# A fused graph network on one core: x turned in 32 by 32 squares by VectorE, lr turned two tiles at once, the diagonal added by GpSimd

## The chip, the cores and the metric

One core of a Trainium2 chip. The time is that of one execution of the program on the device, in microseconds; shown is the median of 3 runs. In the profile TensorE is PE (its weight loads PEld), VectorE is DVE, ScalarE ACT, GpSimd POOL, SyncE SP.

## What is computed

32 graphs of 256 nodes with 128 features, `x` of shape (32, 256, 128), and `adj`, 0 or 1, of shape (32, 256, 256). Two blocks, each with a residual and a LayerNorm:

```
xc   = transpose(x)
h    = relu(bn1(conv1(xc)))                       # 1 tap
conv = transpose(relu(bn2(conv2(h)) + xc))        # 17 taps
s    = x @ w_se.T + b_se                          # 3 columns
dist = |s_n|^2 + |s_m|^2 - 2 s_n . s_m
msg  = relu(x @ w_msg.T + b_msg)
nmp  = (exp(-dist) * adj) @ msg
gru  = GRU cell(input [conv, nmp], state x)       # gates r, z, n
x1   = layernorm(x + gru)
out  = layernorm(x1 + relu(((1 + eps) x1 + adj @ x1) @ W1 + b1) @ W2 + b2)
```

All in float32. Products that need it are made of three matmuls on values split into a part with fewer mantissa bits (`_hi`) and the rest (`_lo`).

## The kernel before

Two graphs form a pair, 512 columns (`T`); there are 16 pairs, and two pairs form a quad, whose 17-tap convolution is computed together as a Winograd-like scheme of 7 points (`point_minus`, `point_plus`, `point_infinite` on TensorE; `v_...`, `conv_pair`, `conv_sum` on VectorE). Features lie on the partitions (`xT`, 128 x 512), nodes on the columns. Every engine runs a program of its own that is written out by hand, and semaphores tie them together. So the order on each engine is the order of the calls in its loop `for i in range(PAIRS - 1)`; step i works on pair i, but turns and convolves x of pair `head(i)` = i + 3 and makes the messages of pair i + 2. Odd steps begin the next quad (`ahead`), even steps finish one. The last pair has code of its own behind the loop (the tail).

In a step, TensorE does in turn: `turn_lr` (the 128 x 128 tiles `lr`, which hold the terms of the distance, are transposed), a point of 15 matmuls, `turn_y` (transposes of yT for the first LayerNorm), `distances`, `turn_x` (4 transposes of x of the head), another point, two x gates, `first_conv`, in even steps `point_plus` once more, `neighbours` (mask times messages, L1483), `aggregate` (adjacency times x1, L1483), gates, `messages`, `gin_out` (L1537).

VectorE does in a step: `state_out` (d L1013, yT L1015), LayerNorm statistics (L1028, L1022, L1034 to L1042), `turn_adj` (32 x 32 transposes of the adjacency, which was loaded as squares, L979), `split_x` (L858), `conv_pair` (L926, L927), `mask` (L987), `adj_diagonal` (L994: adds 1 + eps to the diagonal of the same tile after the mask has used it), convolution work, `new_gate` (u L1005, L1008), `message_out` (s_nat L963, msg_pre L968), `v_second` (L911), `ln2_residual` (L1054).

ScalarE copies x out of PSUM twice (`copy_x`: x_hi L593, xT L594), copies the turned lr (`copy_rows` L626, L627), takes the exponential L632, applies LN1 (`ln1_apply` L698, four copies), makes the ReLU of the first convolution (L605, two), r (L669), n (L675). GpSimd computes the power of LN (`scale_shift` L521 to L525), builds lr (`build_lr` L497 to L515), adds b2 (L530), and d = x - n (L554). SyncE issues the loads: x of pair k goes to one of three tiles `x_nat`, when x of pair k - 3 has been turned; adjacency to one of two.

The y transposes wait for yT (`y_ready`), `neighbours` for the mask (`amask_ready`) and in even steps also for the ReLU of the first convolution (`h1_ready`), because the two use the same PSUM bank:

```
pe.wait_ge(msg_ready, i + 1)
pe.wait_ge(amask_ready, i + 1)
if i % 2 == 0 and head(i) is not None:
    pe.wait_ge(h1_ready, head(i) + 1)
```

Of the kernel before, what the change touches and what calls it, by code (L numbers as in the profile page):

```python
# [4 lines left out]
F32 = mybir.dt.float32  # L5
# [8 lines left out]
def build_program(nc, x, adj, w_se, b_se, conv1_w, bn1_g, bn1_b, bn1_m, bn1_v, conv2_w, bn2_g, bn2_b, bn2_m,  # L14
# [30 lines left out]
    SQ = 32  # L45
    assert D == P and M == P and HID == 2 * P and TAPS == 17 and PAIRS % 2 == 0 and PAIRS >= 6
# [37 lines left out]
    x_pairs = x.rearrange("(i b) (m p) d -> i m b p d", b=BP, p=2)  # L84

# [4 lines left out]
    with ExitStack() as ctx:  # L90
# [41 lines left out]
        bmsg_row = sb("bmsg_row", [P, D])  # L132
        bse_row = sb("bse_row", [P, 3])
# [6 lines left out]
        x_nat = [sb(f"x_nat{k}", [P, BP, 2, D]) for k in range(NAT_RING)]  # L140
# [15 lines left out]
        msg_pre = sb("msg_pre", [P, TILES, D])  # L156
        msg = [sb(f"msg{k}", [P, TILES, D]) for k in range(2)]
        s_nat = sb("s_nat", [P, TILES, 3])
        s_sq = sb("s_sq", [P, TILES, 3])
        lr = sb("lr", [P, TILES, P], F32R)  # L160
# [126 lines left out]

        x_ready = sem("x_ready")
        s_ready = sem("s_ready")
# [3 lines left out]
        adj_diag_ready = sem("adj_diag_ready")  # L293
# [33 lines left out]
        x1b_ready = sem("x1b_ready")  # L327
        tail_rstd = sem("tail_rstd")
# [63 lines left out]

        def turn_bank(k):
            return {1: GNH, 2: GR}.get(k, A1)
# [15 lines left out]
        def _(sp):  # L410
            def load_x(k):
                if k >= NAT_RING:
                    sp.wait_ge(x_turned, k - NAT_RING + 1)
                sp.dma_start(x_nat[k % NAT_RING][:], x_pairs[k]).then_inc(x_loaded[k % NAT_RING], 16)
# [46 lines left out]
        def _(pool):  # L461
# [14 lines left out]
            for dst, vector in ((bse_row, b_se), (bmsg_row, b_msg), (b2_row, b2), (eps_col, eps)):  # L476
                pool.dma_start(dst[:], vector.partition_broadcast(P)).then_inc(rows_loaded, 16)

            pool.memset(lr[:].bitcast(F32), 0.0).then_inc(consts_ready, 1)
            pool.wait_ge(consts_ready, 2)  # L480
            pool.memset(lr[:, :, 18:24].bitcast(F32), 1.0).then_inc(consts_ready, 1)
            pool.memset(lr[:, :, S_PAD + 12:S_PAD + 18].bitcast(F32), 1.0).then_inc(consts_ready, 1)
            pool.wait_ge(consts_ready, 4)
# [7 lines left out]
            def build_lr(k):  # L491
# [4 lines left out]
                pool.wait_ge(s_ready, k + 1)  # L496
                pool.tensor_tensor(s_sq[:], s_nat[:], s_nat[:], ALU.mult)  # L497
                pool.tensor_tensor(lr[:, :, 12:15], s_nat[:], s_nat[:], ALU.mult)
                pool.tensor_copy(hi, s_nat[:]).then_inc(s_hi_ready, 1)

                pool.wait_ge(s_hi_ready, k + 1)
                pool.tensor_tensor(lo, s_nat[:], hi.bitcast(F32), ALU.subtract)
# [29 lines left out]

            pool.wait_ge(rows_loaded, 16 * 4)
# [34 lines left out]
            tail_scale(TAIL_LN1_WHOLE, WHOLE)  # L568
            pool.wait_ge(y2_ready, PAIRS - 2)
# [12 lines left out]
        def _(act):  # L582
# [7 lines left out]
            def copy_x(k):  # L590
                bank = turn_bank(k)
# [16 lines left out]
            def shift_x(k):  # L608

                act.wait_ge(xT_ready, k + 1)  # L610
# [5 lines left out]
            def relu_msg(k):  # L616
# [3 lines left out]
                act.activation(msg[k % 2][:], msg_pre[:], ACT.Relu).then_inc(msg_ready, 1)  # L620

            def copy_rows(i):
# [3 lines left out]
                act.activation(left[:], ps[0:S_ROWS, GNH, :], ACT.Copy)  # L626
                act.activation(right[:], ps[S_PAD:S_PAD + S_ROWS, GNH, :], ACT.Copy).then_inc(rows_ready, 1)  # L627
# [139 lines left out]
            for i in range(PAIRS - 1):  # L767
# [86 lines left out]
        def _(dve):  # L854
            def split_x(k):

                dve.wait_ge(xT_ready, k + 1)
                dve.tensor_tensor(x_lo[k % RING][:], ps[:, turn_bank(k), :], x_hi[k % RING][:].bitcast(F32),  # L858
                                  ALU.subtract).then_inc(x_ready, 1)
# [855 lines left out]
```

## Time and profile before

| | |
|---|---|
| median of 3 runs | 416.21 us (416.19 to 416.26) |
| the profiled execution's own time | 416.19 us |
| its span | 414.4 us |
| mean granted clock of TensorE | 0.996 |
| busy, TensorE matmul | 392.8 us (95%) |
| busy, VectorE | 347.0 us (84%) |
| busy, ScalarE | 251.8 us (61%) |
| busy, GpSimd | 132.0 us (32%) |
| DMA | 19.47 MB, mean 47 GB/s |

The span is that of the instructions in the profile; the rest of the execution's time lies around it. Matmuls are pipelined, and their shown durations overlap: the pace is read from starts, or from the chain of waits, where each piece has only the time by which it moves the chain on. A row of a timeline gives start, duration, engine, line, operation, output and inputs, how many were merged (x4), and in brackets the idle time just before it with what ended it. The chain of waits is the chain of work that ended last, followed back.

### The profile page before, as it was taken

The numbers are of one execution on the slowest core, as the hardware profiler recorded it, in microseconds if no ns is written. First come the engines' busy times: TensorE is split into PE (matmuls) and PEld (weight loads), VectorE is DVE, ScalarE is ACT, GpSimd is POOL, SyncE is SP. The second block draws the span as 40 slices with busy tenths as digits, with TensorE's granted clock in tenths as the row PEclk, the third lists the DMA queues.
The fourth block names the chain that finished last, engine by engine and source line by source line (L and its number), as shares of the span: only waits on it lengthen the run. The fifth ranks groups of instructions, "written<-read, shape, count | busy, mean of one in ns | idle before, by whom it ended". The sixth has DMA issues, their size and how long they took to land.

```text
span 414.4 us, 7015 instructions
## 1 busy us (share of the span) xinstructions
PE 392.8 (95%) x2382; PEld 343.9 (83%) x2382; DVE 347.0 (84%) x761; ACT 251.8 (61%) x479; POOL 132.0 (32%) x306
## 2 busy tenths in 40 slices
PE   6999978999999999999999999999999999999784
PEld 6899767888888898888888898888889888888553
DVE  6799978698969989698969989698969988695886
ACT  2566366567675667557675768556765766547253
POOL 5132021251415123241414214241514315270224
PEclk9999999999999999999999999999999999999998
DMA  8802002030301203030301203020110202000001
GB/s 231 215 26 69 9 20 59 2 77 27 76 27 49 55 2 97 5 78 25 78 27 36 67 2 77 27 51 28 33 44 1 70 8 52 25 4 25 2 25 51
DMA packets 44361, 19.47 MB, mean 47 GB/s; under 512 B 34547, under 2 KB 44166, under 8 KB 44198
## 3 DMA queue, kind: packets, MB, share of 16 engines
q1 hardware_dynamic: 44030, 17.77, 16.2%
q10 hardware_dynamic: 168, 1.12, 0.8%
q0 software_dynamic: 128, 0.13, 0.3%
q8 instruction: 19, 0.31, 0.3%
q14 instruction: 16, 0.13, 0.1%
HBM read 14.82 MB, written 4.19 MB: 46 GB/s over the span
## 4 chain that ended last, share of the span: by engine, by line
PE 63%; DVE 21%; ACT 5%; issue 4%; POOL 4%; DMA 1%; POOLq 0%; DVEq 0%; ACTq 0%
PE ps L1483 13%; PE ps L1278 11%; PE ps L1280 11%; PE ps L1279 11%; PE ps L1537 4%; POOL d L554 3%; DVE adjT L979 2%; PE ps L1526 2%; PE ps L1417 2%; PE ps L1524 2%; PE ps L1525 2%; DVE st L1022 1%; DMA late<-in_L_gnn_conv_w_dram 1%; DVE st L1028 1%; DVE yT L1015 1%
## 5 line engine op out<-in xcount | busy, mean ns | idle before, releaser
L1278 PE MATMUL ps<-v_hi,w_hi 128*128 128x256 f32 x272 | 81.7, 301 | 1.9 <-DVE v_lo L911 1.7
L1279 PE MATMUL ps<-v_lo,w_hi 128*128 128x256 f32 x272 | 77.5, 285 | 0.0
L1280 PE MATMUL ps<-v_hi,w_lo 128*128 128x256 f32 x272 | 77.4, 284 | 0.0
L554 POOL TENSOR_TENSOR d<-xT,n_t 128x512 f32<-128x512 f32 x15 | 22.8, 1523 | 107.5 <-ACT n_t L675 107.5
L1278 PEld LDWEIGHTS ps<-v_hi,w_hi 128*128 128x128 f32 x272 | 51.3, 189 | 3.8 <-DVE v_lo L911 1.9
L1279 PEld LDWEIGHTS ps<-v_lo,w_hi 128*128 128x128 f32 x272 | 51.4, 189 | 0.8
L1280 PEld LDWEIGHTS ps<-v_hi,w_lo 128*128 128x128 f32 x272 | 51.4, 189 | 0.0
L530 POOL TENSOR_TENSOR late<-x,b_row 128x512 f32<-128x512 f32 x14 | 18.2, 1302 | 74.4 <-DVE v_t L877 51.6
L1483 PE MATMUL ps<-amask,msg 128*128 128x256 f32 x128 | 30.8, 384 | 3.3 <-issue 2.4
L939 DVE SCALAR_TENSOR_TENSOR yc<-m_pm,ls,yc 128x512 f32<-128x512 f32 x48 | 33.8, 747 | 0.0
L1537 PE MATMUL ps<-gin,hidden 128*128 128x128 f32 x256 | 31.5, 276 | 0.6 <-ACT hidden L716 0.4
L1483 PE MATMUL ps<-adjT,x 128*128 128x256 f32 x128 | 30.4, 380 | 0.9 <-DVE x L1210 0.9
L1537 PEld LDWEIGHTS ps<-gin,hidden 128*128 128x128 f32 x256 | 30.0, 192 | 1.3 <-ACT hidden L849 0.6
L1005 DVE SCALAR_TENSOR_TENSOR u<-r_t,ghn 128x512 f32<-128x512 f32 x15 | 10.4, 692 | 24.7 <-ACT r_t L669 24.7
L1483 PEld LDWEIGHTS ps<-amask,msg 128*128 128x128 f32 x128 | 23.1, 190 | 9.0 <-issue 6.5
L632 ACT ACTIVATE ps<-ps 128x1024 f32<-128x1024 f32 x16 | 16.1, 1008 | 21.9 <-PE ps L1447 21.9
L643 ACT ACTIVATE v_hi<-v_t 128x552 fp32r<-128x552 f32 (+1 forms) x32 | 19.6, 612 | 15.7 <-DVE v_t L877 15.0
L1483 PEld LDWEIGHTS ps<-adjT,x 128*128 128x128 f32 x128 | 24.1, 190 | 4.7 <-DVE x L1210 1.0
L911 DVE TENSOR_TENSOR v_lo<-v_t,v_hi 128x552 fp32r<-128x552 f32 (+1 forms) x32 | 21.2, 662 | 5.6 <-ACT v_hi L643 5.4
L724 ACT ACTIVATE late<-late,shift,rstd 128x128 f32<-128x128 f32 x60 | 24.6, 488 | 1.1 <-POOL shift L525 1.1
L523 POOL TENSOR_TENSOR rstd<-var,minus_half 128x8 f32<-128x8 f32 (+1 forms) x16 | 24.5, 1530 | 0.0
L669 ACT ACTIVATE r_t<-ps,b_rs 128x512 f32<-128x512 f32 x15 | 10.3, 690 | 23.2 <-PE ps L1280 23.2
(202 smaller groups left out, 1067.9 us busy)
## 6 DMA issues: line engine op xcount, KB each, us to landing
adj_sq<-in_adj_dram SPq DMA_DIRECT2D x64, 128.0 KB, 2.8
x_nat<-in_x_dram SPq DMA_DIRECT2D x16, 256.0 KB, 2.7
out_dram<-late SPq DMA_DIRECT2D x15, 256.0 KB, 2.2
late<-in_L_gnn_conv_w_dram ACTq DMA_DIRECT2D x1, 1088.0 KB, 5.6
ih_nat<-in_L_gnn_w_ih_dram SPq DMA_DIRECT2D x1, 384.0 KB, 4.0
gin<-in_L_gnn_W_dram SPq DMA_DIRECT2D x2, 128.0 KB, 3.3
out_dram<-late SPq DMA_DIRECT2D x2, 128.0 KB, 1.7
hh_nat<-in_L_gnn_w_hh_dram SPq DMA_DIRECT2D x1, 192.0 KB, 8.0
```

Of the source, the lines that this page charges most:

```text
L523: pool.tensor_tensor(rstd[:, slots], var[:, slots], minus_half[:, slots], ALU.pow).then_inc(ln_rstd, 1)
L530: pool.tensor_tensor(x1b, x1[:], b2_row[:].unsqueeze(1).to_broadcast([P, TILES, D]), ALU.add)\
L554: pool.tensor_tensor(d[:], xT[i % T_RING][:], n_t[:], ALU.subtract).then_inc(d_ready, 1)
L643: act.activation(v_hi[:, vs, :], v_t[:, vs, :], ACT.Copy).then_inc(v_hi_ready, 1)
L724: ins = act.activation(out_tile(i)[:, t, :], y2[:, t, :], ACT.Identity, bias=shift[:, TILES + t:TILES + t + 1], scale=rstd[:, TILES + t:TI ...
L911: dve.tensor_tensor(v_lo[:, vs, :], v_t[:, vs, :], v_hi[:, vs, :].bitcast(F32), ALU.subtract)\
L939: ins = dve.scalar_tensor_tensor(sums(q, p1), pm, ls[:, p1, a:a + 1], sums(q, p1), ALU.mult, ALU.add)
L1278: pe.matmul(dst, w_hi[:, block_, :], moving_hi, start=start, stop=False)
L1279: pe.matmul(dst, w_hi[:, block_, :], moving_lo, start=False, stop=False)
L1280: return pe.matmul(dst, w_lo[:, block_, :], moving_hi, start=False, stop=stop)
L1483: ins = pe.matmul(ps[:, bank, k * N:(k + 1) * N].rearrange("c (p n) -> c p n", p=2), stationary[:, 2 * k + t, :], columns, start=(t == 0), ...
L1537: ins = pe.matmul(ps[:, bank, t * P:(t + 1) * P], hidden[:, h, t * P:(t + 1) * P], gin2[:, h, :], start=(h == 0), stop=(h == 1))
```

## The change

1. From pair 4 on (`NATURAL` = 4), x is loaded as 32 x 32 squares, with 4 transfers of 64 KB in runs of 128 bytes instead of one in runs of 512, and VectorE transposes the squares into xT (`turn_x` on VectorE, one instruction of 128 x 512), at the end of the step before the one in which TensorE did it, between `message_out` or `v_second` and `ln2_residual`. TensorE has no `turn_x` for these pairs. ScalarE makes x_hi out of xT with one copy instead of two copies out of PSUM, and does it before the exponential; VectorE's `split_x` reads xT in SBUF, not PSUM.
2. lr has 64 columns for each tile instead of 128, so one transpose turns two tiles: 2 for a pair instead of 4. ScalarE copies the rows in 4 pieces of 24 x 256 instead of 2 of 24 x 512.
3. s and the message are one addition on VectorE (528 columns), and GpSimd reads s out of `msg_pre`.
4. `adj_diagonal` is GpSimd's, behind d of the step and after yT of it (`y_ready`); in the tail, behind the first power.
5. `turn_adj` of even pairs (from pair 2 on) and of the last one is done in the step before, just ahead of `new_gate`. Odd pairs keep their place.
6. `aggregate` and TensorE's `turn_x` wait for other semaphores, as their PSUM bank is shared less.

The core of the diff (semaphores, tile names and the setup of constants left out):

```diff
+    NATURAL = AHEAD + 1
+    x_squares = x.rearrange("(i b) (r n p) (k c) -> i k n p (b r) c", b=BP, n=SQ, p=2, c=SQ)
...
             def load_x(k):
...
+                if k < NATURAL:
+                    sp.dma_start(tile[:].rearrange("m (b p d) -> m b p d", b=BP, p=2), x_pairs[k]).then_inc(loaded, 16)
+                else:
+                    for at in range(P // SQ):
+                        dst = tile[at * SQ:(at + 1) * SQ].rearrange("n (p r c) -> n p r c", p=2, c=SQ)
+                        sp.dma_start(dst, x_squares[k, at]).then_inc(loaded, 16)
...
# GpSimd
+            def adj_diagonal(i):
+                pool.wait_ge(amask_ready, i + 1)
+                at = adjT[i % 2][:].rearrange("c t (p b m) -> c (t p) b m", p=2, b=BP)[:, 0:4:3]
+                pool.tensor_tensor(at, at, diag[:].unsqueeze(1).unsqueeze(1).to_broadcast([P, 2, BP, P]), ALU.add)\
+                    .then_inc(adj_diag_ready, 1)
...
                 pool.tensor_tensor(d[:], xT[i % T_RING][:], n_t[:], ALU.subtract).then_inc(d_ready, 1)
+                pool.wait_ge(y_ready, i + 1)
+                if i == 0:
+                    pool.wait_ge(eps_ready, 1)
+                adj_diagonal(i)
...
             tail_scale(TAIL_LN1_WHOLE, WHOLE)
+            adj_diagonal(PAIRS - 1)
...
# ScalarE
             def copy_x(k):
+                if k >= NATURAL:
+                    act.wait_ge(x_squared, k - NATURAL + 1)
+                    act.activation(x_hi[k % RING][:], xT[k % T_RING][:], ACT.Copy).then_inc(x_hi_ready, 1)
+                    return
...
-                act.activation(left[:], ps[0:S_ROWS, GNH, :], ACT.Copy)
-                act.activation(right[:], ps[S_PAD:S_PAD + S_ROWS, GNH, :], ACT.Copy).then_inc(rows_ready, 1)
+                for n, tile in enumerate((left, right)):
+                    for t in range(2):
+                        at = (2 * t + n) * S_PAD
+                        ins = act.activation(tile[:].rearrange("s (k t m) -> s t k m", k=BP, t=2)[:, t],
+                                             ps[at:at + S_ROWS, GNH, 0:BP * P].rearrange("s (k m) -> s k m", k=BP),
+                                             ACT.Copy)
+                ins.then_inc(rows_ready, 1)
...
+                elif head(i) is not None:
+                    copy_x(head(i))
                 exponential(i)
...
# VectorE
+            def turn_x(k):
+                dve.wait_ge(x_loaded[k % NAT_RING], 16 * x_transfers(k))
+                squares = x_in[k % NAT_RING][:].rearrange("n (p b r) -> n b p r", p=2, b=BP)
+                dve.transpose(xT[k % T_RING][:].rearrange("c (b p r) -> c b p r", b=BP, p=2), squares).then_inc(x_squared, 1)
...
-                turn_adj(i)
+                if i == 0 or not even:
+                    turn_adj(i)
...
                 mask(i)
-                adj_diagonal(i)
...
+                if not even or i == PAIRS - 2:
+                    turn_adj(i + 1)
                 new_gate(i)
...
                 if ahead is not None:
                     v_second(ahead, 2)
+                if i + 1 < PAIRS and head(i + 1) is not None:
+                    turn_x(head(i + 1))
                 if i >= 1:
                     ln2_residual(i)
...
             last = PAIRS - 1
             conv_second(last)
-            turn_adj(last)
             state_out(last - 1)
...
# TensorE
-                for t in range(TILES):
-                    ins = pe.transpose(ps[:, GNH, t * P:(t + 1) * P], lr[:, t, :].bitcast(F32), ident[:])
+                for k in range(BP):
+                    two_tiles = lr[:].bitcast(F32).rearrange("c (k t) f -> c k (t f)", k=BP)[:, k, :]
+                    ins = pe.transpose(ps[:, GNH, k * P:(k + 1) * P], two_tiles, ident[:])
...
-                if head(i) is not None:
+                if head(i) is not None and head(i) < NATURAL:
                     turn_x(head(i))
```

How the rows stand on VectorE at the end of step 1, an odd one, from the gate's convolution values to yT. Before (`L1005` and `L1008` are `new_gate`, `L1054` the residual of LN2):

```order
L877 SCALAR_TENSOR_TENSOR v_t<-ev 128x276
L1005 SCALAR_TENSOR_TENSOR u<-r_t,ghn 128x512
L1008 SCALAR_TENSOR_TENSOR u<-u,ps 128x512
L963 TENSOR_TENSOR s_nat<-ps,bse_row 128x12
L968 TENSOR_TENSOR msg_pre<-ps,bmsg_row 128x512
L911 TENSOR_TENSOR v_lo<-v_t,v_hi 128x552
L1054 TENSOR_TENSOR late<-ps,late 128x512
L1013 SCALAR_TENSOR_TENSOR d<-z_t,d 128x512
L1015 SCALAR_TENSOR_TENSOR yT<-xT,d 128x512
```

And now:

```order
L935 SCALAR_TENSOR_TENSOR v_t<-ev 128x276
L1035 STREAM_TRANSPOSE adjT<-adj_sq 128x1024
L1053 SCALAR_TENSOR_TENSOR u<-r_t,ghn 128x512
L1056 SCALAR_TENSOR_TENSOR u<-u,ps 128x512
L1024 TENSOR_TENSOR msg_pre<-ps,msg_row 128x528
L969 TENSOR_TENSOR v_lo<-v_t,v_hi 128x552
L906 STREAM_TRANSPOSE xT<-x_in 128x512
L1102 TENSOR_TENSOR late<-ps,late 128x512
L1061 SCALAR_TENSOR_TENSOR d<-z_t,d 128x512
L1063 SCALAR_TENSOR_TENSOR yT<-xT,d 128x512
```

The adjacency transpose of pair 2 has come in ahead of `new_gate`, the x transpose ahead of the residual, and s_nat is gone.

VectorE in step 2, an even one, from the last small operation of LN1 (`var`) to the first convolution operation behind the mask. Before:

```order
L1042 SCALAR_TENSOR_TENSOR var<-sq,var 128x8
L979 STREAM_TRANSPOSE adjT<-adj_sq 128x1024
L858 TENSOR_TENSOR x_lo<-ps,x_hi 128x512
L926 SCALAR_TENSOR_TENSOR m_pm<-m_minus,ps 128x4x64
L927 SCALAR_TENSOR_TENSOR m_pm<-ps,m_minus 128x4x64
L987 TENSOR_TENSOR amask<-ps,adjT 128x1024
L994 TENSOR_TENSOR adjT<-adjT,diag 128x2x256
L903 SCALAR_TENSOR_TENSOR v_t<-g 128x276
```

And now:

```order
L1090 SCALAR_TENSOR_TENSOR var<-sq,var 128x8
L916 TENSOR_TENSOR x_lo<-xT,x_hi 128x512
L984 SCALAR_TENSOR_TENSOR m_pm<-m_minus,ps 128x4x64
L985 SCALAR_TENSOR_TENSOR m_pm<-ps,m_minus 128x4x64
L1043 TENSOR_TENSOR amask<-ps,adjT 128x1024
L961 SCALAR_TENSOR_TENSOR v_t<-g 128x276
```

The adjacency transpose and the diagonal are gone from here, and x_lo reads xT where it read PSUM.

GpSimd from the addition of b2 in step 1 to LN1 of step 2. Before:

```order
L530 TENSOR_TENSOR late<-x,b_row 128x512
L554 TENSOR_TENSOR d<-xT,n_t 128x512
L521 TENSOR_TENSOR neg_mean<-mean,minus_half 128x8
L523 TENSOR_TENSOR rstd<-var,minus_half 128x8
L525 TENSOR_TENSOR shift<-neg_mean,rstd 128x8
```

And now:

```order
L556 TENSOR_TENSOR late<-x,b_row 128x512
L586 TENSOR_TENSOR d<-xT,n_t 128x512
L562 TENSOR_TENSOR adjT<-adjT,diag 128x2x256
L547 TENSOR_TENSOR neg_mean<-mean,minus_half 128x8
L549 TENSOR_TENSOR rstd<-var,minus_half 128x8
L551 TENSOR_TENSOR shift<-neg_mean,rstd 128x8
```

The diagonal stands between d and LN1's small operations.

## Rows read from the trace of the kernel before

**Rows 1.** Windows: busy time per engine (instructions), clock, DMA share, GB/s, us 241 to 288.
```profile
241.00:288.00 47.00, 46.52 (x287) 40.98 (x286) 40.23 (x87) 31.09 (x60) 15.47 (x34) 1.00 0.16 40
```

**Rows 2.** Chain of waits, odd step, TensorE: start, us, what.
```profile
244.34 0.44 PE ps L1435 x4
...
247.77 0.59 PE ps L1375 x4
...
252.43 3.69 PE ps L1483 x16
```

**Rows 3.** Timeline, odd step, VectorE: start, us, instruction, idle time and its releaser.
```profile
244.38 0.69 DVE L1054 TENSOR_TENSOR late<-ps,late 128x512 f32<-128x512 f32 x1 [0.56 <-PE ps L1537]
...
245.70 0.69 DVE L1015 SCALAR_TENSOR_TENSOR yT<-xT,d 128x512 f32<-128x512 f32 x1
...
249.88 0.65 DVE L858 TENSOR_TENSOR x_lo<-ps,x_hi 128x512 fp32r<-128x512 f32 x1
...
251.12 1.21 DVE L987 TENSOR_TENSOR amask<-ps,adjT 128x1024 f32<-128x1024 f32 x1
```

**Rows 4.** Timeline, step 13, TensorE: the products with the mask.
```profile
345.84 1.97 PE L1483 MATMUL ps<-amask,msg 128*128 128x256 f32 x8 [0.69 <-issue]
```

**Rows 5.** Timeline, even step, all engines, us 269 to 278.
```profile
269.29 0.42 PEld L1500 LDWEIGHTS ps<-ident,yT 128*128 128x128 f32 x4 [0.30 <-DVE yT L1015]
...
271.56 1.24 DVE L979 STREAM_TRANSPOSE adjT<-adj_sq 128x1024 f32<-128x1024 f32 x1
...
271.72 1.65 POOL L523 TENSOR_TENSOR rstd<-var,minus_half 128x8 f32<-128x8 f32 x1
...
274.42 1.50 ACT L698 ACTIVATE x<-ps,shift,rstd 128x128 f32<-128x128 f32 x4
...
274.66 0.47 PE L1399 MATMUL ps<-x_hi,conv_hi 128*128 128x512 f32 x1 [0.23 <-ACT m_minus L649]
...
275.79 1.06 ACT L605 ACTIVATE hs<-ps,bn_shift,bn_scale 128x256 f32<-128x256 f32 x2
...
277.27 1.89 PE L1483 MATMUL ps<-amask,msg 128*128 128x256 f32 x8
```

**Rows 6.** Timeline, step 14, TensorE: y transposes, and the `point_plus` before the products.
```profile
362.71 0.66 PE L1500 MATMUL ps<-ident,yT 128*128 128x128 f32 x4
...
367.30 0.28 PE L1278 MATMUL ps<-v_hi,w_hi 128*128 128x256 f32 x1
```

**Rows 7.** Timeline, end of an odd step, us 263 to 268.
```profile
263.59 0.69 DVE L1005 SCALAR_TENSOR_TENSOR u<-r_t,ghn 128x512 f32<-128x512 f32 x1 [2.65 <-ACT r_t L669]
...
265.85 0.72 DVE L911 TENSOR_TENSOR v_lo<-v_t,v_hi 128x552 fp32r<-128x552 f32 x1
...
265.90 1.81 POOL L554 TENSOR_TENSOR d<-xT,n_t 128x512 f32<-128x512 f32 x1 [3.61 <-ACT n_t L675]
...
267.39 0.59 ACT L626 ACTIVATE left<-ps 24x512 fp32r<-24x512 f32 x1 [0.79 <-PE ps L1435]
```

**Rows 8.** Groups by line: count, busy us, mean ns, idle before.
```profile
L530 POOL TENSOR_TENSOR late<-x,b_row 128x512 f32<-128x512 f32 x14 | 18.2, 1302 | 74.4 <-DVE v_t L877 51.6 <-DVE ev L885 22.8
...
L994 DVE TENSOR_TENSOR adjT<-adjT,diag 128x512 f32<-128x512 f32 x16 | 11.2, 702 | 0.6
...
L963 DVE TENSOR_TENSOR s_nat<-ps,bse_row 128x12 f32<-128x12 f32 x16 | 2.7, 166 | 0.7
```

**Rows 9.** Timeline, tail, us 384 to 397.
```profile
384.42 1.23 DVE L979 STREAM_TRANSPOSE adjT<-adj_sq 128x1024 f32<-128x1024 f32 x1
...
387.10 0.63 PE L1500 MATMUL ps<-ident,yT 128*128 128x128 f32 x4 [1.38 <-DVE yT L1015]
...
395.45 1.02 POOL L523 TENSOR_TENSOR rstd<-var,minus_half 128x4 f32<-128x4 f32 x1
...
395.75 0.43 DVE L1234 SCALAR_TENSOR_TENSOR u<-r_t,ghn 128x256 f32<-128x256 f32 x1 [0.37 <-ACT r_t L681]
```

**Rows 10.** DMA issues: size of each and median us to landing.
```profile
adj_sq<-in_adj_dram SPq DMA_DIRECT2D x64, 128.0 KB, 2.8
```

More of the change, by code:

```diff
@@ L131, in build_program @@
         eps1 = sb("eps1", [P, 1])
[L132 to L133 removed]
+        msg_row = sb("msg_row", [P, SW])
+        bmsg_row, bse_row = msg_row[:, 0:P], msg_row[:, P:P + 3]
         b2_row = sb("b2_row", [P, D])
@@ L138, in build_program @@
         zeros = sb("zeros", [P, TILES, 6])
-        x_nat = [sb(f"x_nat{k}", [P, BP, 2, D]) for k in range(NAT_RING)]
+        x_in = [sb(f"x_in{k}", [P, T]) for k in range(NAT_RING)]
         adj_sq = [sb(f"adj_sq{k}", [P, BP * 2 * N]) for k in range(2)]
@@ L390, in build_program, with wait_xT, x_transfers @@
         STEPS = 6
+        def wait_xT(engine, k):
+            if k < NATURAL:
+                engine.wait_ge(xT_ready, k + 1)
+            else:
+                engine.wait_ge(x_squared, k - NATURAL + 1)
+        def x_transfers(k):
+            return sum(1 if j < NATURAL else P // SQ for j in range(k % NAT_RING, k + 1, NAT_RING))
         def turn_bank(k):
@@ L411, in load_x @@
             def load_x(k):
-                if k >= NAT_RING:
-                    sp.wait_ge(x_turned, k - NAT_RING + 1)
-                sp.dma_start(x_nat[k % NAT_RING][:], x_pairs[k]).then_inc(x_loaded[k % NAT_RING], 16)
+                before = k - NAT_RING
+                if before >= NATURAL:
+                    sp.wait_ge(x_squared, before - NATURAL + 1)
+                elif before >= 0:
+                    sp.wait_ge(x_turned, before + 1)
+                tile, loaded = x_in[k % NAT_RING], x_loaded[k % NAT_RING]
+                if k < NATURAL:
+                    sp.dma_start(tile[:].rearrange("m (b p d) -> m b p d", b=BP, p=2), x_pairs[k]).then_inc(loaded, 16)
+                else:
+                    for at in range(P // SQ):
+                        dst = tile[at * SQ:(at + 1) * SQ].rearrange("n (p r c) -> n p r c", p=2, c=SQ)
+                        sp.dma_start(dst, x_squares[k, at]).then_inc(loaded, 16)
             def load_adj(i):
@@ L1219, in _ @@
             mask(last)
-            adj_diagonal(last)
             dve.wait_ge(agg_done, last - 1)
@@ L1371, in turn_x @@
                     pe.wait_ge(x_ready, k)
-                    if k - AHEAD >= 2:
-                        pe.wait_ge(y2_ready, k - AHEAD - 1)
                 for t in range(TILES):
-                    ins = pe.transpose(ps[:, turn_bank(k), t * P:(t + 1) * P], x_nat[k % NAT_RING][:, t // 2, t % 2, :],
+                    ins = pe.transpose(ps[:, turn_bank(k), t * P:(t + 1) * P], x_in[k % NAT_RING][:, t * P:(t + 1) * P],
                                        ident[:])
@@ L1511, in aggregate @@
                 if bank == A1:
-                    if head(i + 1) is not None:
-                        pe.wait_ge(x_ready, head(i + 1) + 1)
-                    elif i >= 1:
+                    if i == 0:
+                        pe.wait_ge(x_ready, NATURAL)
+                    else:
                         pe.wait_ge(y2_ready, i)
```

64 lines of the change are left out of this document (30 added, 34 removed).

## The prediction

> **What bounds the kernel now.** I first read busy time by stretch. In one steady stretch of 47 us (two pairs of graphs, one odd and one even step) TensorE is busy for 46.52 us, VectorE for 40.23, ScalarE for 31.09 and GpSimd for 15.47 at a granted clock of 1.00 [rows 1]. So TensorE is nearly full, and each transpose taken from it seems to be a gain. Whether it is one is read from the places where TensorE waits for VectorE, and there are two for each step: the transposes of y (`turn_y`), which wait for `state_out`, and the products with the mask (`neighbours`), which wait for `mask`.
>
> In an odd step, the chain of waits has the turning of lr at 0.44 us and that of x at 0.59, and the neighbour products start at 252.43 [rows 2]. VectorE's timeline shows `ln2_residual` starting at 244.38 after 0.56 of idle time, released by the output matmuls, then yT, which ends at 246.39 (245.70 + 0.69), the x split at 249.88, and the mask from 251.12 to 252.33 [rows 3]. It has no idle time from 244.38 to there, `conv_pair` between split and mask included. The products start 0.10 after the mask. So in an odd step TensorE's work and VectorE's chain are of the same length: 6.04 us from the end of yT to the products. Step 13 confirms it: it has no x left to turn, and there the products wait 0.69 [rows 4].
>
> An even step is different. The y transposes start at 269.29 after a wait of 0.30; on VectorE the adjacency transpose follows at 271.56 and holds up the x split and `conv_pair` behind it; the first convolution on TensorE starts at 274.66, after 0.23 of waiting for a copy that waits for that pair; the products start at 277.27 [rows 5]. From transposes to products: 7.98 us. In step 14, which has neither x nor first convolution, TensorE needs 4.59 from the y transposes to the last point before that place (362.71 to 367.30) [rows 6].
>
> **The change part by part.** The sum is made against the profiled execution: 416.19 us, of which 414.4 is the span. The median of the runs is 416.21, so the same number serves.
>
> 1. *x turned by VectorE, pairs 4 to 15 (12 of them).* TensorE loses 4 transposes each, 0.59 us by the chain [rows 2]. VectorE gains a 128x512 transpose; its 128x1024 one takes 1.24 [rows 5], so between 0.62 (half) and 1.24 (all of it fixed); 12 columns take 0.17 [rows 8], nearly all of it fixed, so (1.24 − 0.16) / 2 + 0.16 = 0.70, of which some 0.05 lies beside the neighbour: I take 0.65. It stands between `message_out` (odd: behind `v_second`) and `ln2_residual`, in front of which VectorE idles for 0.56 where an even step ends [rows 3]. Where an odd one ends, `v_lo` is done at 266.57; 0.65 and the residual's 0.69 lead to 267.9, less what point 5 saves, and `state_out` waits there for GpSimd's d until 267.71 anyway [rows 7]. What sticks out is 0 to 0.1: I take 0.
>
> 2. *Odd steps.* The 0.59 comes off TensorE before the products, but the mask is not earlier: adjacency transpose, x split, pair and mask keep their order. Gain 0; the wait before the products grows to some 0.7 or 0.8.
>
> 3. *Even steps 2 to 12, six of them: the adjacency transpose has moved to the step before.* There VectorE idles 2.65 us in front of `new_gate` [rows 7], so its 1.24 is hidden. In the even step VectorE is done with the pair about 1.2 earlier, TensorE is 0.59 shorter, and by step 14's measure the first convolution can start 4.59 after the y transposes, at 273.88 instead of 274.66. Then come its three matmuls and the 15 of `point_plus`, 277.27 − 274.66 = 2.61 us, so 276.5. But these products also wait for ScalarE's two ReLU copies of the convolution, which follow the four LN1 copies: start 274.42, ReLUs at 275.79, end 276.85 [rows 5]. The LN1 copies need GpSimd's power (271.72, 1.65 us) and 0.28 of small work behind it. In the new order the x split stands where the adjacency transpose stood, and reads both operands from SBUF (xT is no longer in PSUM). In this trace such a VectorE operation holds up GpSimd: d takes 1.81 beside `v_lo` at 265.85 [rows 7], where the like GpSimd operation has a mean of 1.30 [rows 8]. So I let the power start when the split ends, at about 272.25: shift at 274.2, LN1 copies 274.22, ReLUs 275.6 to 276.65, products 276.7. That is 0.57 earlier than 277.27. Were the power not held up, it is TensorE's 276.5 less a few hundredths: 0.8. And if copies and conv hardly move, 0.3. Six steps: 3.4, between 1.8 and 5.0.
>
> 4. *lr turned two tiles at once.* 2 transposes instead of 4, 0.22 us [rows 2], in all 16 steps, but 15 matmuls later the y transposes wait for yT in both kinds of step, and yT hangs on gin_out and d, not on this. Gain 0 but in step 14 (0.2, where nothing waits behind it). ScalarE copies the rows in 4 pieces of 24x256 where it had 2 of 24x512 at 0.59 [rows 7]: between 1.18 and 2.36 in all, I take 1.5, as half the columns should take somewhat over half the time. In an odd step the copies can start at about 244.6 and the distances come behind yT and its transposes at about 247.0, so even 2.36 is covered, and in an even step there is more room.
>
> 5. *s and message in one addition.* VectorE saves a small operation of 0.17 [rows 8], about half of which lies beside its neighbour: 0.08 in its queue. In odd steps `v_lo` and with it the end of its hold on d come 0.07 earlier: 7 times, 0.5. Between 0 and 0.6.
>
> 6. *Diagonal added by GpSimd.* VectorE loses 0.70 behind the mask [rows 8], where it isn't late except in step 0; there I count 0.2 (0 to 0.7). GpSimd gets 1.30 [rows 8] after yT; VectorE's statistics, with one SBUF operand, run beside it, and LN1's small operations come 1.6 after yT. Covered by 0.3; if it isn't, LN1 is late by the rest.
>
> 7. *Tail.* The last adjacency transpose stands between `conv_second` and the last `state_out`, at 384.42, and TensorE waits 1.38 for that yT [rows 9]. Moved into step 14's wait, it gives back 1.2 (1.0 to 1.4).
>
> Sum: 3.4 + 0.2 + 0.5 + 0.2 + 1.2 = 5.5 us; 416.2 − 5.5 = **410.7**. With all low ends, 1.8 + 1.0 = 2.8, it is 413.4, with all high ones, 5.0 + 0.2 + 0.6 + 0.7 + 1.4 = 7.9, 408.3.
>
> **A rule against the row.** GpSimd's power runs from 395.45 to 396.47, and VectorE's u with two SBUF operands starts at 395.75, inside it, and takes 0.43 [rows 9]; so the power does not keep VectorE out. The Trainium skill, page "SBUF — State Buffer", section "Who interferes with whom", says that whichever of the two issues first has the shared pair for the whole instruction and the other fully blocks. On d beside v_lo (1.81 for 1.30) the trace agrees; on the power it does not. By the rule the sum would be that of rival B.
>
> **The rivals.**
> A. *TensorE alone bounds it.* Then every transpose removed counts: 12 x 0.59 + 16 x 0.22 + 1.2 = 11.8, so 404.4. For it: 46.52 of 47 us busy. Against it: step 13 waits 0.69 for the mask with no x to turn [rows 4], and yT is waited for. Only a part of it could come true, if VectorE's chain in odd steps shortened.
>
> B. *The power blocks the x split in odd steps.* The split there comes at 249.88 behind the adjacency transpose, while the power, started with that transpose, runs until some 250.5. If it must wait for it, 0.65 is added to mask and products, six times, 3.9: 414.6. Against it: u at 395.75 [rows 9]. This is what the rule just cited would do.
>
> C. *Slower: the x transpose and GpSimd's d exclude each other.* d starts 1.3 us long at an even step's end while the new transpose comes up 0.4 later; if it waits, `ln2_residual`, `state_out` and the y transposes are late by 0.85. In odd steps d, already behind `v_lo`, would wait for the transpose too: 0.6 more. That is 1.45 for two steps, six times: 8.7 against a gain of 5.5, so 419.4. It decides from 0.9 us for two steps on. Against it: the adjacency transpose, which like this one reads a single SBUF operand, runs beside GpSimd's power at 271.72, and neither is stretched: the power's 1.65 for 8 columns fits the 1.02 that it takes for 4 in the tail, with no transpose beside it [rows 5, 9].
>
> D. *The x squares land late.* Four transfers with 128-byte runs for each pair instead of one. The adjacency's, twice as large each, land in 2.8 us [rows 10], and there are over 20 us for it. If VectorE had to wait 2 us each time: 24, 435.
>
> **How the numbers follow.** Forecast 0.77, A (or a good part of it) 0.07, B 0.06, C 0.05, D 0.01, and 0.04 for what I haven't seen, which I put to no change. The range takes the forecast's own ends, 408.3 to 413.4, rather a little wider at the low end for a part of A: 407.8 to 413.4; it leaves out 0.2. About 0.2% (0.8 us) is what can be told from no change: faster 0.90, same 0.04, slower 0.06.
>
> **What would show it.** Per pair of steps the period falls from 47.0 to 46.3 or 46.4. In odd steps the products wait 0.7 to 0.9 for the mask, more than now, and the length from yT to products stays 6.0. In even steps it falls from 7.98 to 7.4, with the power starting only behind the x split. The x transpose takes 0.70 or a little less and d is no longer than before. The forecast is wrong if the odd steps become shorter (A), if the x split of odd steps starts more than 0.2 after the adjacency transpose (B), or if yT comes later after the output matmuls than 2.05 us (C).

## The result, and the profile after

The changed kernel takes 414.34 us (median of 6 runs, 412.16 to 414.78) beside 416.20 for the kernel before on the same chip: ratio 0.9946, 95% interval 0.9924 to 0.9968. So it is faster, by 1.9 us and not by the 5.5 of the forecast; 414.34 lies above the range. The runs spread over 2.6 us where those of before lay within 0.2, and the mean granted clock differs between them: 0.999 in the profiled run (412.16 us, span 410.3), 0.994 at 413.33, 0.990 at 414.3 to 414.8.

The profiled execution did nearly what was forecast for the steady part. One stretch of 47 us in the view by windows (its length, the busy times of PE, PEld, DVE, ACT and POOL with instruction counts, then clock, DMA share, GB/s):

```profile
248.00:295.00 47.00, 46.03 (x280) 40.46 (x279) 40.64 (x85) 31.06 (x62) 20.46 (x37) 1.00 0.14 35
```

TensorE has 0.5 us less and GpSimd 5 us more than in [rows 1]. The odd step, VectorE, GpSimd and the products on TensorE:

```profile
242.08 1.28 POOL L586 TENSOR_TENSOR d<-xT,n_t 128x512 f32<-128x512 f32 x1 [9.08 <-ACT n_t L722]
...
242.42 0.70 DVE L906 STREAM_TRANSPOSE xT<-x_in 128x512 f32<-128x512 f32 x1
...
244.44 0.69 DVE L1063 SCALAR_TENSOR_TENSOR yT<-xT,d 128x512 f32<-128x512 f32 x1
...
247.62 1.65 POOL L549 TENSOR_TENSOR rstd<-var,minus_half 128x8 f32<-128x8 f32 x1
...
248.63 0.65 DVE L916 TENSOR_TENSOR x_lo<-xT,x_hi 128x512 fp32r<-128x512 f32 x1
...
249.86 1.21 DVE L1043 TENSOR_TENSOR amask<-ps,adjT 128x1024 f32<-128x1024 f32 x1
...
251.18 1.97 PE L1532 MATMUL ps<-amask,msg 128*128 128x256 f32 x8 [0.56 <-issue]
```

The products of the same step in the kernel before:

```profile
252.43 1.97 PE L1483 MATMUL ps<-amask,msg 128*128 128x256 f32 x8 [0.17 <-issue]
```

From the end of yT (245.13) to the products: 6.05 us, where [rows 2, 3] give 6.04. The lost x transposes turned into a longer wait of the products (0.56 for 0.17; the forecast had 0.7 to 0.9). The x split starts 1.17 after the adjacency transpose (1.16 before) and inside the power, and neither is stretched: rival B did not come. So it is chance that the measured 414.3 lies close to B's 414.6. GpSimd's d beside the new x transpose takes 1.28, no more than before (behind `v_lo` it takes 1.75 for 1.81), and yT ends 2.05 us after the output matmuls, as before: rival C did not come either.

The even step:

```profile
267.98 0.66 PE L1549 MATMUL ps<-ident,yT 128*128 128x128 f32 x4 [0.25 <-DVE yT L1063]
...
270.25 0.71 DVE L916 TENSOR_TENSOR x_lo<-xT,x_hi 128x512 fp32r<-128x512 f32 x1
...
270.42 2.05 POOL L549 TENSOR_TENSOR rstd<-var,minus_half 128x8 f32<-128x8 f32 x1
...
274.18 1.06 ACT L647 ACTIVATE hs<-ps,bn_shift,bn_scale 128x256 f32<-128x256 f32 x2
```

The products follow at 275.38: 7.40 us from the y transposes, where [rows 5] give 7.98; this is as forecast. The power, which started 0.17 after the split, took 0.40 more than in the odd step.

Two things had not been forecast. First, the start was late: the second x landed late in this one execution, and TensorE waited for it and later for lr:

```profile
10.95 0.66 PE L1423 MATMUL ps<-ident,x_in 128*128 128x128 f32 x4 [0.59 <-DMA x_in<-in_x_dram]
...
24.77 0.44 PE L1484 MATMUL ps<-ident,lr 128*128 128x128 f32 x2 [0.89 <-POOL lr L541]
```

Second, the other five runs were longer still, at a lower mean clock, and there was no profile of them. So what made the kernel's gain small seemed to lie outside the steady steps. That set the first question for the experiments.

### The profile page after: what moved, and what is told of

It reads as the page before. It is cut to its first block, busy times and chain, and to the rows that moved or that the text cites. A ratio compares the mean times of both kernels' runs of the same rounds, so it can differ in the third digit from the quotient of the medians.

```text
span 410.3 us, 6925 instructions
## 1 busy us (share of the span) xinstructions
PE 385.7 (94%) x2302; PEld 337.3 (82%) x2302; DVE 343.6 (84%) x741; ACT 252.8 (62%) x499; POOL 165.7 (40%) x323
## 3 DMA queue, kind: packets, MB, share of 16 engines
q10 hardware_dynamic: 168, 1.12, 0.9%
## 4 chain that ended last, share of the span: by engine, by line
PE 67%; DVE 17%; issue 7%; ACT 3%; DMA 2%; POOL 2%; SPq 1%; DVEq 0%; POOLq 0%
PE ps L1532 14%; PE ps L1329 13%; PE ps L1331 12%; PE ps L1330 12%; DVE yT L1063 2%; PE ps L1549 2%; DVE d L1061 2%; PE ps L1496 2%; DMA x_in<-in_x_dram 2%; PE ps L1465 2%; DVE xT L906 2%; DVE late L1102 2%; DVE v_lo L969 2%; PE ps L1575 1%; PE ps L1573 1%
## 5 line engine op out<-in xcount | busy, mean ns | idle before, releaser
L556 POOL TENSOR_TENSOR late<-x,b_row 128x512 f32<-128x512 f32 x14 | 18.1, 1290 | 55.6 <-DVE v_t L935 51.3
L562 POOL TENSOR_TENSOR adjT<-adjT,diag 128x512 f32<-128x512 f32 x16 | 20.3, 1270 | 26.1 <-DVE yT L1063 25.9
L745 ACT ACTIVATE x<-ps,shift,rstd 128x128 f32<-128x128 f32 x56 | 21.1, 458 | 15.5 <-POOL shift L551 15.5
L549 POOL TENSOR_TENSOR rstd<-var,minus_half 128x8 f32<-128x8 f32 (+1 forms) x16 | 27.2, 1702 | 0.0
```

What stands on the lines that cost most here:

```text
L549: pool.tensor_tensor(rstd[:, slots], var[:, slots], minus_half[:, slots], ALU.pow).then_inc(ln_rstd, 1)
L562: pool.tensor_tensor(at, at, diag[:].unsqueeze(1).unsqueeze(1).to_broadcast([P, 2, BP, P]), ALU.add)\
L745: ins = act.activation(x1[:, t, :], ps[:, bank, t * P:(t + 1) * P], ACT.Identity, bias=shift[:, t:t + 1], scale=rstd[:, t:t + 1])
```

## The experiments

The theory: the steps were costed well, and the missing 3 us are TensorE's clock, which falls somewhere. Rivals: the steady part is worth less than its trace says, or the gain goes into the start (late transfers, late lr). The runs of one kernel fall into clusters. "Level" below is the time of the shortest cluster, whose runs have no fall in the clock but for the last microseconds (in the profile of the kernel before the clock is 0.93 in us 408 to 412, behind nearly all of TensorE's work, and 1.00 in every 4 us ahead of that). Medians mix the clusters.

### e1: the changed kernel again

> The changed kernel once more, untouched, for a second profile. Its profiled run took 412.16 us at a mean granted clock of 0.999, its other five runs 413.3 to 414.8 at 0.990 to 0.994. If the clock is what makes them longer, a profile at 0.990 shows some 5 us more at the low level in one place, and the run is 1.5 to 2.5 us longer there, with the steady period still 46.4. If the late start (the second x lands at 10.9 us, the step-1 neighbour products 1.3 later than before) is a chance of one execution, it is gone in the new profile; if it belongs to the kernel, it stands at 65.5 again.

Measured: 411.23, 412.79, 412.91, 413.11, 414.17, 414.29. The profiled one is 414.29, at 0.989. TensorE in the view by windows, from 52 us on:

```profile
52.00:56.00 4.00, 2.09 (x16) 1.85 (x16) 3.74 (x7) 2.70 (x5) 1.20 (x1) 0.95 0.00 0
56.00:60.00 4.00, 4.00 (x24) 4.00 (x23) 1.39 (x2) 2.19 (x6) 1.38 (x2) 0.63 0.42 68
60.00:64.00 4.00, 2.78 (x16) 1.87 (x14) 3.40 (x13) 1.54 (x2) 1.87 (x4) 1.00 0.00 0
64.00:68.00 4.00, 3.12 (x8) 2.29 (x9) 3.24 (x7) 3.10 (x7) 2.52 (x12) 0.73 0.58 133
```

The third number from the end is the granted clock: twice it falls to the low one of its two levels (1.2 GHz for 2.4), each time behind a stretch in which TensorE is busy for only half or two thirds of the time (2.09 of the 4 us in which the first fall begins, 2.78 of the 4 ahead of the second). The instructions there show where it begins:

```profile
54.67 0.39 PE L1329 MATMUL ps<-v_hi,w_hi 128*128 128x256 f32 x1 [1.91 <-DVE v_lo L969]
...
55.26 0.29 PE L1330 MATMUL ps<-v_lo,w_hi 128*128 128x256 f32 x1
...
57.57 0.41 PE L1330 MATMUL ps<-v_lo,w_hi 128*128 128x256 f32 x1
...
63.96 0.50 PE L1447 MATMUL ps<-x_hi,conv_hi 128*128 128x512 f32 x1 [1.22 <-DVE x_lo L916]
...
65.81 3.65 PE L1532 MATMUL ps<-amask,msg 128*128 128x256 f32 x8 [0.88 <-DVE amask L1043]
```

The matmuls start 0.122 us apart until 55.6, then 0.213 until 58.85, then 0.122 again: 3.2 us at the low level, in which 15 matmuls lose 1.4 us. The like happens again over the neighbour products (3.65 for 1.97). Two such losses make the distance from 411.2 to 414.3, one that to 412.8. The period, the time for a pair of steps, is 46.4, and the second x was turned at 9.78, so its late landing was chance. Lr still was late: it was turned at 23.50, where the kernel before had 22.70.

The kernel before, run 29 times beside these, now had a second cluster too, 1.6 us up: 20 runs at 416.0 to 416.4, 9 at 417.8 to 417.9, none higher. There is no profile of one of the 9.

### e2, e3, e4: which part brings the steady gain

e2 has, in the kernel before, only this of the change:

```diff
-                turn_adj(i)
+                if i == 0 or not even:
+                    turn_adj(i)
...
+                if not even or i == PAIRS - 2:
+                    turn_adj(i + 1)
                 new_gate(i)
...
             conv_second(last)
-            turn_adj(last)
```

> The kernel before with one part of the change alone: the adjacency transpose of even steps and of the last step is done a step earlier. By the forecast's mechanism the even steps give what TensorE lets them, with 0.59 of x transposes still on it: the products 0.2 earlier (277.08 for 277.27), 1.2 in six steps, and the tail 1.2: 413.8, period 46.8. If the x transposes do not matter at all in even steps, 0.57 each: 411.6, period 46.4. If the adjacency transpose was hidden anyway, only the tail: 415.0, period 47.0.

e3 takes just this back out of the changed kernel.

> The changed kernel with the adjacency transposes back in their old places, all else as changed. By the forecast's mechanism nothing of the steady gain is left, since VectorE's chain ends last in both kinds of step: period 47.0, tail 1.2 longer: 416.8 at a clock of 0.999. If TensorE's lost transposes gave the gain, the period stays at 46.4 and only the tail is longer: 413.4.

e4 is the changed kernel with `NATURAL = PAIRS`: TensorE turns every x, ScalarE copies it from PSUM, and the old waits are back.

> The changed kernel with x turned by TensorE in all 16 pairs, as before, all else as changed. By the forecast's mechanism even steps lose 0.2 to 0.6 each of their 0.57 (TensorE has 0.59 more), odd steps nothing: period 46.6 to 47.0, 413.5 to 415.5. If the x transposes on TensorE never counted, period 46.4 and 412.2. If the late start comes from the transfers of x in squares, it is gone here: step-1 neighbour products at 64.2; if from the merged s and message or from chance, it stays.

Measured, with the distances between the starts of the neighbour products of successive steps read from the traces (steps that hold a low stretch left out):

| | level, us | even products after odd ones | odd after even | step 14 to 15 |
|---|---|---|---|---|
| before | 416.2 | 24.85 | 22.12 to 22.33 | 21.40 |
| e2, only adjacency moved | 415.1 | 24.85 | 22.13 to 22.31 | 20.28 |
| e3, all but that | 415.6 | 24.80 | 22.13 | 21.19 |
| e4, all but x by VectorE | 414.1 | 24.79 | 22.13 | 20.05 |
| changed | 411.2 | 24.21 | 22.20 | 20.06 |

So e2 is the third case of its expectation, e4 the first of its own, and e3 has the period expected for VectorE's chain (46.94). Its level is 1.2 below the expected 416.8, mostly because the expectation started from 412.16, the run with the late x: from the level of the changed kernel, 411.2, e3 is 4.4 away where 4.6 were expected. Against the kernel before, each kind of step is some 0.05 shorter in e3, and the tail 0.5 with its end. The 0.64 us of the even step needs both parts; each alone brings 0 to 0.06. e4's even step shows why (ScalarE's copy of x from PSUM, then VectorE's split; e2 has the same wait of 1.04):

```profile
273.55 0.60 ACT L636 ACTIVATE xT<-ps 128x512 f32<-128x512 f32 x1
...
274.19 0.69 DVE L915 TENSOR_TENSOR x_lo<-ps,x_hi 128x512 fp32r<-128x512 f32 x1 [1.04 <-ACT xT L636]
```

With the adjacency transpose out of the way, VectorE idles for 1.04 us until ScalarE has copied the x that TensorE turned. The kernel before had shown this copy in the step of [rows 5]:

```profile
272.05 0.61 ACT L594 ACTIVATE xT<-ps 128x512 f32<-128x512 f32 x1
```

It ends at 272.66, the adjacency transpose there at 272.80, and the split starts at 272.73. So two ways lead to the split (y transposes, distances, x transposes, exponential, two copies; or the statistics and the adjacency transpose), and neither was longer by more than 0.14 us: removing one gives nothing. The step 14 to 15 column is the tail: 1.12 by the adjacency transpose alone.

e4 still has the late lr (23.98 with x turned at 10.26), so neither the squares of x nor turning them on VectorE is its cause. And e3 and e4 have low stretches in 9 runs of 12 each, e2 in 3.

### e5, e6, e7: is it the clock

e5 is the changed kernel with something to do for TensorE in the three waits, transposes of the identity (e6: only the first 14 of them; e7: the kernel before with the first 14 and the last 6):

```diff
                     turn_lr(i)
+                if i == 1:
+                    for _ in range(14):
+                        pe.transpose(ps[:, A1, 0:P], ident[:], ident[:])
...
                 x_gates(i)
+                if i == 1:
+                    for _ in range(9):
+                        pe.transpose(ps[:, A1, 0:P], ident[:], ident[:])
...
+                if i == 1:
+                    for _ in range(6):
+                        pe.transpose(ps[:, A1, 0:P], ident[:], ident[:])
                 neighbours(i)
```

> The changed kernel with 29 more transposes of the identity, which nobody reads, in TensorE's two longest waits of the start: 14 in front of the points of step 1 (idle 1.91 us there), 9 in front of its first convolution (1.22) and 6 in front of its neighbour products (0.88). If low-clock stretches of 3 us behind these waits, 1.6 us each, are what separates 411.2 from 412.8 and 414.3 us, all runs lie at 411.2 to 411.6 with a clock of 0.996 or more. If the clock falls by chance, whatever TensorE does there, the runs spread over 411.2 to 414.5 as before.

> The same with the 14 of the first wait alone. If each low stretch belongs to the wait ahead of it, the one at 55.6 us is gone and the one at 64.7 still comes in part of the runs: 411.3 and 412.9, none at 414.3. If the first wait decides for both, all runs are at 411.3.

> The kernel before with 14 and 6 such transposes at the first and the last of these places. Its runs on one chip were at 416.2 (20 of 29) and at 417.9 (9 of 29). By the clock theory all are at 416.2 now, none at 417.9. By chance as a cause, a third are at 417.9 again.

Measured: e5 411.11 to 411.28 (4 runs), ratio 0.9866 (0.9843 to 0.9889); e6 411.22, 411.31, 411.50, 412.53, 412.57; e7 416.02 to 416.39 in 12 runs of 12, while before beside it had 6 of 17 at 417.7 to 417.9. Two of the four windows shown for e1, now of e5, then the later one of e6's 412.57:

```profile
52.00:56.00 4.00, 3.63 (x32) 3.40 (x31) 3.82 (x7) 2.63 (x5) 1.12 (x1) 1.00 0.00 0
...
64.00:68.00 4.00, 3.78 (x19) 3.19 (x18) 3.14 (x6) 2.81 (x6) 1.19 (x4) 1.00 0.46 105
```

```profile
64.00:68.00 4.00, 3.70 (x9) 2.96 (x10) 2.41 (x5) 1.67 (x5) 1.06 (x4) 0.57 0.43 98
```

29 transposes that nobody reads take 3 us off the runs that had two low stretches, as the stretches go. With the first wait filled only the second low stretch is left: each belongs to the wait ahead of it. That is what was expected of all three.

### e8: s apart again

e5 with s added by its own small operation ahead of the message, as in the kernel before.

> The changed kernel with the 29 transposes, and with s added by an operation of its own ahead of the message, as before. By the theory that build_lr of pair 0 is late (lr turned at 23.50 instead of 22.6) because s comes with the large addition and VectorE's next operations hold GpSimd up, lr is turned at 22.6 and the first neighbour products come 0.3 to 0.4 earlier; the steady period stays 46.4, since the small operation has room. 0.2 to 0.4 less than with the transposes alone: 410.9 to 411.2. By the forecast's point 5 the small operation costs 0.5 in odd steps: 411.7.

Measured: 410.92 to 411.05 (4 runs), ratio 0.9861 (0.9834 to 0.9887), between the two times expected, and both effects are there. Lr is turned at 22.62 where e5 had 23.70, the first products are at 41.81 for 42.29, and the period is 46.48 for 46.41. So merging s into the message saves 0.07 for each pair of steps and costs 0.5 at the start, since `build_lr` begins a whole addition later, among VectorE's next operations.

### e9, e10: does TensorE set the steady steps

e5 with four more transposes of the identity where those of x stood, behind the wait for the PSUM bank that those had, in odd steps 3 to 11 (e9) or in even steps 2 to 12 (e10).

> The kernel of e5 (changed, with the 29 transposes in the start, 411.2 us) with four more transposes of the identity where the four of x once stood, in odd steps 3 to 11, five of them. By the forecast's point 2 TensorE's length does not decide there, as its products wait 0.55 for the mask: the wait shrinks to 0.17, the period stays 46.4, 411.2. If TensorE decides, 0.53 a step: 413.8.

> The same with the four in even steps 2 to 12, six of them. In the trace of e5 TensorE waits for nothing from the y transposes (266.88) to the products (274.28) of an even step, while the ReLU copies that these wait for end at 274.13. If TensorE decides, 0.53 a step less at most a few hundredths: 414.0 to 414.4, period 46.9. If, as the forecast's point 3 has it, GpSimd's power and the copies behind it decide, 0.1 to 0.4 a step: 411.8 to 413.5.

Measured: e9 411.16, period 46.42, as expected of VectorE's chain. e10 411.32 (411.08 to 411.67), period 46.48, below both ranges expected: even products come 0.13 later after odd ones, 0.06 of which the next step gives back, for 0.42 us of work. In the even step the durations shown for merged matmuls had hidden TensorE's slack. In e9 the last matmul of `point_plus`, at a pace of 0.122, and the products, which wait for the ReLU copies, are these:

```profile
273.85 0.28 PE L1331 MATMUL ps<-v_hi,w_lo 128*128 128x256 f32 x1
274.24 1.97 PE L1532 MATMUL ps<-amask,msg 128*128 128x256 f32 x8
```

So 0.27 us are free between them. The 0.42 us of e10 fill this gap, and the rest is about the 0.13. In neither kind of step of the changed kernel does TensorE's length decide, full as it looks, though in the even one it is within 0.3 us of it: rival A is out.

### e11, e12: why the change makes the clock fall

e11 is the changed kernel with, in step 1 alone, 2 transposes behind those of lr and 4 where those of x had stood. e12 is the kernel before with only lr turned two tiles at once.

> The changed kernel, in step 1 alone, with as many transposes of the identity as the change took from TensorE there: 2 behind those of lr and 4 where those of x stood. If it is this lost work that lets the clock fall, the runs are at 411.2 and, in a third, at 412.8, as with the kernel before, and none has two low stretches. If the change lets it fall for another reason (later lr, longer copies), most runs are at 412.8 and 414.3.

> The kernel before with lr turned two tiles at once, and nothing else. No step of it should be shorter: 416.0 to 416.2 where the clock holds, and the four copies of the rows are covered. With 0.22 us less work for TensorE in front of the first long wait, more runs than 16 in 52 should show the low stretch: half or more at 417.9, some at 419.5. If the x transposes alone matter for the clock, a third as before.

(The kernel before had 15 such runs of 52 by then, not 16, and 18 of 63 where the expectation of e14 has 19.) Low-clock stretches of all runs, told by their time and mean clock:

| kernel | runs | none | one | two |
|---|---|---|---|---|
| before | 80 | 60 | 20 | 0 |
| changed (with e1 and e14) | 18 | 2 | 9 | 7 |
| e2 | 12 | 9 | 2 | 1 |
| e3 / e4 | 24 | 6 | 10 | 8 |
| e12, before with lr in two | 12 | 5 | 5 | 2 |
| e11, six transposes back | 4 | 4 | 0 | 0 |
| e6, 14 in the first wait | 5 | 3 | 2 | 0 |
| e5, e8, e9, e10, e13: all three waits filled | 21 | 21 | 0 | 0 |
| e7, before with two waits filled | 12 | 12 | 0 | 0 |

e12's level is 415.9, so turning lr in two makes no step longer; between the products of steps 14 and 15 it brings 0.21 us (21.19 for 21.40). But it has low stretches in 7 runs of 12 (before: 3 of 17 on the same chip, 20 of 80 in all), and so a median of 417.42 (ratio 1.0016, 0.9998 to 1.0034). In e12 TensorE loses two of the four transposes ahead of the first wait, 0.22 us, and the wait grows from 1.68 to 1.89. With so few runs chance could make such a difference about 3 times in 100, and e12 has ScalarE's four copies as well, so alone it is weak evidence.

e11 is stronger: six transposes put back, and none of 4 runs has a low stretch, where 16 of 18 runs of the changed kernel had. All four have a clock of 0.999 and spans of 409.2 to 409.4 us, that of the level. Three of their times (411.62, 412.22, 412.32; the fourth is 411.15) are up to 1.1 us higher only by time outside the span. The first profile, 412.16, is another case: its span is 410.3, from the late x. The chip is not the cause either: e13 below and e14 ran on the same one, five runs without a low stretch and six with.

The window of the first wait in four profiles, before, e11, e12 and e14:

```profile
52.00:56.00 4.00, 2.32 (x20) 2.08 (x19) 3.04 (x7) 2.79 (x5) 1.29 (x1) 1.00 0.00 0
52.00:56.00 4.00, 2.32 (x20) 2.09 (x19) 3.79 (x7) 2.65 (x5) 1.15 (x1) 1.00 0.01 2
52.00:56.00 4.00, 2.11 (x13) 1.87 (x12) 2.99 (x7) 2.90 (x6) 1.28 (x1) 0.83 0.00 0
52.00:56.00 4.00, 2.10 (x15) 1.87 (x14) 3.90 (x8) 2.51 (x5) 1.00 (x1) 0.89 0.00 0
```

In the profile of e3 TensorE is busy for 2.10 us of this window too, at a clock of 1.00. So e14 and e3 are equally busy there, and the clock falls in one and not in the other: the lost work makes a fall more frequent and does not decide it for one execution.

### e13 and e14

e13 is e8 with this:

```diff
-                if i == 0 or not even:
+                if i < 2:
                     turn_adj(i)
...
                     conv_out_infinite(q)
+                    if i >= 2 and i + 1 < PAIRS - 1:
+                        turn_adj(i + 1)
                     conv_second(i)
```

> The kernel of e8 (411.0 us) with the adjacency transposes of odd steps 3 to 13 done a step earlier too, in front of the subtraction of the last convolution in even steps, where VectorE idles 0.70 us. By the forecast's point 2 VectorE's chain from yT to the mask sets the odd steps: it is 1.16 shorter, and TensorE, whose products wait 0.55, becomes the bound: 0.5 a step less, six steps, 3.0 in all: 408.0, or 408.0 to 410.0 if the 0.5 us by which VectorE reaches u later in even steps comes back as a later yT. If GpSimd's power (246.31 to 247.96) and ScalarE's copies behind it decide in odd steps, nothing: 411.0.

> The changed kernel a third time, to count its low-clock stretches against those of e11 (none in 4 runs with a clock of 0.999) and of the kernel before (one in 19 of 63 runs, never two). By the theory that six transposes of step 1 make the difference, 10 runs in 12 of it had one or two, so here again most runs lie at 412.8 and 414.3, and few at 411.2.

Measured: e13 408.75 to 408.91 (5 runs), ratio 0.9814 (0.9796 to 0.9832): faster than both kernels. e14: 412.63 to 414.62, clocks 0.990 to 0.995, none at the level; its profile has one low stretch, at the same place as e1's first. In e13 the odd step's VectorE and products:

```profile
241.80 0.69 DVE L1066 SCALAR_TENSOR_TENSOR yT<-xT,d 128x512 f32<-128x512 f32 x1
...
244.82 0.71 DVE L917 TENSOR_TENSOR x_lo<-xT,x_hi 128x512 fp32r<-128x512 f32 x1
245.99 0.42 DVE L985 SCALAR_TENSOR_TENSOR m_pm<-m_minus,ps 128x256 f32<-128x256 f32 x1 [0.47 <-issue]
```

```profile
247.98 1.97 PE L1537 MATMUL ps<-amask,msg 128*128 128x256 f32 x8
```

The products come 5.49 after the end of yT, not 6.04, with no wait shown. VectorE now idles 0.47 itself ahead of `conv_pair`, so its chain is no longer the longest. Odd products come 21.65 to 21.72 after even ones, for 22.20: 0.54 in each of the steps 3 to 11, 2.7 in all. Step 13 gave nothing, and the even steps, the start and the end lost 0.4 together, so the run is 2.2 us shorter where 3.0 were expected. So VectorE's chain did set the odd steps, as the forecast's point 2 had it.

## Why the prediction was wrong, by its own steps

e5's trace is the changed kernel without low stretches, so it is set against the trace of before, piece by piece, by the starts of the neighbour products (us):

| stretch | before | e5 | difference |
|---|---|---|---|
| to step 0 | 41.90 | 42.29 | +0.39 |
| 0 to 1 | 22.31 | 22.14 | −0.17 |
| odd to even, six | 149.09 | 145.25 | −3.84 |
| even to odd, five | 110.96 | 111.01 | +0.05 |
| 12 to 14 | 44.88 | 44.90 | +0.02 |
| 14 to 15 | 21.40 | 20.06 | −1.34 |
| 15 to the end of the span | 23.9 | 23.7 | −0.2 |
| sum | 414.4 | 409.3 | −5.1 |

- **The step that failed is a term that the sum lacked: the clock.** The forecast read "a granted clock of 1.00" from one steady stretch [rows 1] and took it for the whole kernel and every run. What TensorE lost was put at "Gain 0" in points 2 and 4, for step 1 too. There it stood in front of waits of 1.7 and 0.8 us, and without it the clock falls in most runs, at 1.6 us for each low stretch. With the level of 411.2 the forecast would have been 0.5 off; of the six runs of the result four have two low stretches on top and one has one, by time and clock, and so the median is 414.34. Shown by e5, e6, e7 (filling the waits removes the stretches) and e11 (so does putting back six transposes in step 1); e12 (0.22 us less makes them more frequent) points the same way.
- Part 1 (x transpose 0.65, sticks out 0 to 0.1; 0.70 measured) and part 2 (odd steps gain 0; 6.05 for 6.04): right, shown by e9 and e13, but for the wait ahead of the products, 0.56 where 0.7 to 0.9 were named.
- Part 3 (even steps 3.4): 7.40 for 7.98, 3.5 in six steps; the rest of the 3.84 is the 0.06 a step of part 5. The size was right, a reason was not: the adjacency transpose was taken to be all that held up the split, and moved alone, in e2, it brought 0.0. ScalarE's copy of x was as late as that transpose; that VectorE now makes xT itself is what the gain also rests on. And the power wasn't held until the split's end but stretched by 0.40. (The upper end of 5.0 is six times 0.8 and should be 4.8.)
- Part 4 (lr, 0.2): 0.21, by e12, between the products of steps 14 and 15; ScalarE's four copies take 1.53, forecast 1.5. Its price, at nothing in the sum, was the clock.
- Part 5 (s and message, 0.5): 0.4 in the steady steps (e8 against e5), and 0.5 lost at the start, which the forecast hadn't costed: it followed the merged addition in VectorE's queue and not GpSimd's `build_lr` behind it.
- Part 6 (0.2 in step 0): step 0 to 1 is 0.17 shorter. e3, e4 and e8 have this too, so it needs none of the changes to x, the adjacency and s; the diagonal was not tried alone, so its share is not shown. GpSimd's 1.27 for it was hidden.
- Part 7 (tail, 1.2): 1.12 by e2 alone; 1.34 with part 4. TensorE's wait for the last yT fell from 1.38 [rows 9] to 0.26.

## What to carry to other kernels

Before taking work from TensorE, look where it is idle within a few microseconds after that work: a few short matmuls in front of a wait of a microsecond or two can be what holds the clock up (e11), so read the granted clock in small windows over the start and the waits, and of several executions. When the runs fall into clusters, compare clusters, their clocks and their spans before explaining the median. And where two chains of equal length end at one operation, shorten both or neither.

## What had not been expected of the hardware

- **The clock.** With 0.22 us less TensorE work ahead of a wait of 1.7 us (e12) a low stretch came in 7 runs of 12, where it had come in 20 of 80; the first stretch of e1 lasted 3.2 us. In e1 it begins after TensorE has gone on at the high level for 0.9 us behind the wait, so it shows on instructions that are not its cause. The Trainium skill, page "TensorE: Matmul & The Clock Gate", section "Part 1: The HAM clock gate (the "warmup" mystery)", says that the gate follows how busy the engine has been recently; the traces agree: TensorE was busy for 2.09 us of the 4 us in which e1's first fall begins, and for 3.63 of the same 4 in e5, which has none. How busy it was does not tell it alone, as e14 and e3 show with 2.10 each.
- **GpSimd beside VectorE.** The rule weighed in the prediction, that whichever issues first has the shared pair for the whole instruction and the other fully blocks (the Trainium skill, page "SBUF — State Buffer", section "SBUF: two separate sides", for a VectorE instruction with two SBUF inputs and a GpSimd one that reads SBUF), holds one way here. With VectorE first, a power that starts 0.17 inside VectorE's split takes 2.05 for 1.65: 0.40 more, with 0.54 of the split still to come. In the same way d beside `v_lo` [rows 7] takes 0.54 more (1.81 for 1.27), with 0.67 to come. With GpSimd first nobody is held up: a split that starts 1.0 inside a power takes 0.65, and the power 1.65. The small operations of lr take 0.68 to 0.73 for 0.21 beside VectorE's work on two SBUF operands (POOL L523 to L525 in the changed kernel, 272.71 to 274.73).
